# Numbering expert tiles by the group of their first row, and summing the weighted choices of fourteen token groups inside the expert stage

## The chip, the cores and the metric

The kernel runs on one core of one Trainium2 chip. The metric is the device time of one launch in microseconds (us); the number compared is the median of several runs. Engines are named as in the profile: PE is TensorE (PEld its weight loads), DVE is VectorE, ACT is ScalarE, POOL is GpSimd, SP is SyncE. DMA transfers are issued by SP, ACT and POOL, each into a queue of its own, and all are carried by the same 16 DMA engines.

## What is computed

The input x is 8 x 1024 tokens of 256 values (8192 rows). A first layer adds a recurrence over time to x; the change doesn't touch it. The second layer is a mixture of 15 experts, of which each token uses 3, plus one shared expert:

```python
scores = softmax(xt @ gate_w.T); topk_w, topk_idx = top_k(scores, 3)
topk_w = topk_w / (sum(topk_w) + 1e-20)
h = xt @ fc1_w[e].T + fc1_b[e];  xh, g = h[:256], h[256:]
yexp[e] = (gelu(g) * xh * geglu_mult[e]) @ fc2_w[e].T + fc2_b[e]
y  = sum over the 3 chosen e of topk_w * yexp[e]
ys = (gelu(gs) * xs * s_geglu_mult) @ s_fc2_w.T + s_fc2_b      # shared expert, 512 wide
x  = x + y + ys        # xt is the layer norm of x
```

All values are fp32.

## The kernel before, in words

The rows are handled as 16 **groups** of 512 tokens (GROUPS, GT = 4 rows to a partition). Three stages matter.

**Routing** (block at L1277, about 605 to 975 us). For each group: normalise, store the rows to `x_norm`, compute gate logits, pick the best three experts, and rank every choice among all choices of its expert (`choose`, `rank`, `rows`). Beside it the shared expert is computed for the ten groups `group_of[:10]` (G1), and its result is stored to `x_mid`. Group 14 and group 15 are dealt with in this order: 14 is the last of the ten. Each choice of an expert has a rank; ranks are cut into blocks of 128. For each group g and each of 8 blocks around the rank reached (a ring, RING_COLS = 8, so COLS = 15 x 8 = 120 columns), one-hot products (`hots`, `place`, L1630, L1634, L1374, L1419) put the numbers of the choices into `ids_placed[g]`. GpSimd multiplies the one-hots with the numbers (L1374).

At the end of routing, VectorE makes from the counts the **table**: `tile_table` (L1676 to L1683) counts how many tiles each expert needs and, in `owner`, which expert each tile belongs to; `blocks` (L1685) turns counts into block numbers; TensorE spreads these to the 120 columns (L1472, L1473); `tiles_of_blocks` (L1692 to L1706) makes the tile number of each (group, column) and then, for each group, a comparison of 208 tile numbers with it (`tile_hot`, L1706); TensorE multiplies `ids_placed[g]` by `tile_hot[g]` and adds the 16 groups up in one bank (L1478). Meanwhile VectorE makes the weights (L1763 to L1769). `read_ids` (L1709 to L1713) takes the bank to `ids`, the list of 128 choice numbers for each of the XT = 208 tiles. ScalarE then issues the last piece of w1 (L1549, after the products have read `ids_placed`, which lies in its place) and `b2` (L1551, after `ids`, since the one-hots lie in its place).

Tiles are numbered by expert: all tiles of expert 0, then those of expert 1, and so on. So the choices of any group are complete only when all tiles are done.

**Experts** (block at L1799, about 976 to 1620 us). All weights of the 15 experts lie in SBUF. At the start TensorE turns `owner` into a row (L1839) and VectorE makes `tile_expert` from it (L1934, L1937); then VectorE makes `tokens` from `ids` (L1939 to L1943), for which GpSimd waits before the first gather. For each of 208 tiles: GpSimd gathers 128 rows of `x_norm` (L1810, six tiles ahead); TensorE turns them (L1847), ScalarE copies (L1906); TensorE multiplies by w1 (L1858, the columns chosen by a register loaded from `tile_expert`); VectorE adds the bias (`hid`, L1950, `add_bias`); ScalarE gelu (L1913); VectorE multiplies (`glu`, L1958, `gate_glu`); TensorE turns it (L1867), ScalarE copies (L1925); TensorE multiplies by w2 (L1875); VectorE adds the bias (`ye`, L1964, `take_y`); GpSimd scatters the rows to `choice_out` (L1819), where each token has 4 places of 256 values, 3 of them used. The order on an engine is the order in which its program is written: VectorE runs `add_bias(j+1)`, `take_y(j-1)`, `gate_glu(j+1)`, in a hardware loop unrolled by 8. SyncE does nothing in this stage.

**Last stage** (block at L2012, about 1623 to 1775 us). The shared expert for the remaining six groups (G2), by the helper `shared_expert` (products L200, L210, L215, L225; VectorE L262, L271, L276), and for all 16 groups the sum of the three choices with their weights. SyncE loads for each group 1536 KB of choices (L2020) and for ten of them 512 KB of `x_mid` (L2024), in a ring of four, and stores ten groups (L2028); ScalarE loads `xa` (L166), GpSimd loads and stores `xm` (L171, L178). VectorE makes 192 sums of 128 x 256 (L2088), between the parts of the shared expert, in an order written out in `order`.

Of the kernel before, what the change touches and what calls it, by code (L numbers as in the profile page):

```python
# [12 lines left out]
ds = bass.ds  # L13
# [19 lines left out]
def model_kernel(nc, x, W_dt_t, b_dt, W_bc_t, A_log, D_param, gate_t, fc1_t, fc1_b, mult_t, fc2_t,  # L33
# [30 lines left out]
    with ExitStack() as ctx:  # L64
# [1070 lines left out]
        with ExitStack() as part:  # L1135
# [6 lines left out]
            owner = sb("owner", [P, 2])  # L1142
# [16 lines left out]
            over = arena_x[:, left:left + E * TILES].rearrange("p (e i) -> p e i", e=E)  # L1159
# [34 lines left out]
            step_f = sb("step_f", [P, TILES])  # L1194
            two_f = sb("two_f", [P, 2])
            counted = sb("counted", [P, E])
            n_tiles = sb("n_tiles", [P, E])
            tiles_to = sb("tiles_to", [P, E])
            past = sb("past", [P, 2, E])
# [32 lines left out]
            blocks_at = in_b2([GROUPS + 1], E)  # L1232
            first_block = in_b2([GROUPS + 1], COLS)
            ahead_f = in_b2([GROUPS], COLS)
            tile_of = in_b2([GROUPS], COLS)
            ring_no = in_b2([1], COLS)
            last_w1 = (W1N - 1) * W1P
# [37 lines left out]
            CONSTS = 14  # L1275
            EH = (E + 1) // 2
            with nc.Block() as block:  # L1277
# [44 lines left out]
                def _(pool):  # L1322
# [33 lines left out]
                    const(pool.iota(ints[:, 0:TILES], pattern=[[P, TILES]], base=0, channel_multiplier=0))  # L1356
                    const(pool.tensor_copy(step_f[:], ints[:, 0:TILES]))
                    rstds(2)
                    const(pool.iota(ints[:, 0:2], pattern=[[1, 2]], base=0, channel_multiplier=2))
                    const(pool.tensor_copy(two_f[:], ints[:, 0:2]))  # L1360
                    const(pool.iota(ints[0:E, 0:COLS], pattern=[[1, E], [0, RING_COLS]], base=0, channel_multiplier=-1))
                    const(pool.tensor_copy(same_expert, ints[0:E, 0:COLS]))
                    const(pool.tensor_scalar(lower_expert, same_expert, 0.0, None, ALU.is_gt))
                    const(pool.tensor_scalar(same_expert, same_expert, 0.0, None, ALU.is_equal))
# [15 lines left out]
                def _(pe):  # L1380
# [18 lines left out]
                    def rank(g, n_placed):  # L1399
# [72 lines left out]
                    pe.matmul(bank[0:COLS, 3, 0:GROUPS], same_expert, blocks_at[:, 0:GROUPS], start=True, stop=True)  # L1472
                    pe.matmul(bank[0:COLS, 3, GROUPS:GROUPS + 1], lower_expert, blocks_at[:, GROUPS:GROUPS + 1], start=True,  # L1473
                              stop=True).then_inc(blocks_spread, 1)
                    pe.wait_ge(out_kept, GROUPS)
                    for g in range(GROUPS):
                        pe.wait_ge(tiles_hot, g + 1)
                        pe.matmul(bank[:, 5, 0:XT], ids_placed[g], tile_hot[g], start=(g == 0), stop=(g == GROUPS - 1))\  # L1478
                          .then_inc(tile_hot_read, 1)
# [75 lines left out]
                def _(dve):  # L1555
# [44 lines left out]
                    def rows(g):  # L1600
# [5 lines left out]
                        if g == GROUPS - 1:  # L1606
                            dve.tensor_copy(counted[:], bank[:, 7, 96:96 + E])
                            dve.tensor_scalar(counts_at[:, GROUPS:GROUPS + 1], bank[0:E, 7, 65 + g:66 + g], float(P - 1), None,
                                              ALU.add)
# [66 lines left out]
                    def tile_table():  # L1676
                        table(dve.tensor_tensor(over, counted[:].unsqueeze(2).to_broadcast([P, E, TILES]),
                                                step_f[:].unsqueeze(1).to_broadcast([P, E, TILES]), ALU.is_gt))
                        table(dve.tensor_reduce(n_tiles[:], over, AX.X, ALU.add))
                        table(dve.tensor_tensor_scan(tiles_to[:], ones[:, 0:E], n_tiles[:], 0.0, ALU.mult, ALU.add))  # L1680
                        table(dve.tensor_tensor(past[:], two_f[:].unsqueeze(2).to_broadcast([P, 2, E]),
                                                tiles_to[:].unsqueeze(1).to_broadcast([P, 2, E]), ALU.is_ge))
                        table(dve.tensor_reduce(owner[:], past[:], AX.X, ALU.add))  # L1683

                    def blocks():  # L1685

                        counts_i = ints[0:E, 0:GROUPS + 1]
                        table(dve.tensor_copy(counts_i, counts_at))
                        table(dve.tensor_scalar(counts_i, counts_i, 7, None, ALU.logical_shift_right))
                        dve.tensor_copy(blocks_at, counts_i).then_inc(blocks_made, 1)  # L1690

                    def tiles_of_blocks():  # L1692

                        ahead_i = ints[0:COLS, 0:GROUPS]
                        dve.wait_ge(blocks_spread, 1)
                        table(dve.tensor_copy(first_block, bank[0:COLS, 3, 0:GROUPS + 1]))
                        table(dve.tensor_scalar(ahead_f, first_block[:, 0:GROUPS], -1.0, ring_no, ALU.mult, ALU.add))
                        table(dve.tensor_copy(ahead_i, ahead_f))
                        table(dve.tensor_scalar(ahead_i, ahead_i, RING_COLS - 1, None, ALU.bitwise_and))
                        table(dve.tensor_copy(ahead_f, ahead_i))  # L1700
# [304 lines left out]
            def place(g):  # L2005
                return order.index(g)
# [146 lines left out]
```

## Time and profile before

| | us |
|---|---|
| median of 3 runs | 1774.3 (1773.29 to 1775.87) |
| span of the profiled execution | 1775.4 |
| TensorE busy in it | 1511.1 (85%) |
| VectorE busy | 1156.5 (65%) |
| ScalarE busy | 863.1 (49%) |
| GpSimd busy | 998.7 (56%) |

A line of the timeline tells the start and the length of an instruction or of a run of like instructions (x12: twelve of them), its engine, line and operation, what it writes and reads, and in brackets how long its engine had been idle before it and what ended that. Lines with PE and the same number as PEld belong together: a product of fp32 values is two matmul instructions.

### The profile page before, as it was taken

How to read it: one execution, taken by the hardware profiler on the slowest of the kernel's cores; microseconds unless marked ns; L12 is line 12 of the kernel's file. 1: busy time of each engine (PE TensorE's matmuls, PEld its weight loads, DVE VectorE, ACT ScalarE, POOL GpSimd, SP SyncE). 2: the span in 40 equal slices, each digit the busy share in tenths (PEclk: the TensorE clock that was granted, in tenths of full speed). 3: DMA queues.
4: the chain of work that ended last, by engine and by line, in shares of the span. 5: the costliest groups of instructions: out<-in, count | busy, mean ns of one | idle time of the engine just before them, and what ended most of it. 6: DMA issues, size and time to landing. Idle time of an engine off the chain costs nothing. (4 is left out here: it accounts for less than half of the span.)

```text
span 1775.4 us, 25647 instructions
## 1 busy us (share of the span) xinstructions
PE 1511.1 (85%) x6172; PEld 963.2 (54%) x6172; DVE 1156.5 (65%) x2325; ACT 863.1 (49%) x1474; POOL 998.7 (56%) x850
## 2 busy tenths in 40 slices
PE   6893767676677499999897899999999999996997
PEld 3442445444445366666666566666666666663564
DVE  5665999999999656666766344444444444442698
ACT  6887999889898332222210334334333333432210
POOL 6886887888888222322222566666666666662000
PEclk9996887988889789999999899999999999998999
DMA  4333233332332254432132322222222222235895
GB/s 142 133 120 136 73 123 126 112 114 107 119 119 96 98 176 150 150 118 104 48 126 76 112 87 87 89 86 89 87 87 89 87 88 88 87 89 188 301 352 205
DMA packets 68446, 215.81 MB, mean 122 GB/s; under 512 B 13680, under 2 KB 14704, under 8 KB 68208
## 3 DMA queue, kind: packets, MB, share of 16 engines
q1 hardware_dynamic: 41520, 132.71, 20.8%
q0 software_dynamic: 21696, 60.84, 10.4%
q10 hardware_dynamic: 5120, 20.86, 3.3%
q8 instruction: 61, 1.00, 0.2%
q14 instruction: 49, 0.40, 0.1%
HBM read 147.78 MB, written 66.58 MB: 121 GB/s over the span
## 5 line engine op out<-in xcount | busy, mean ns | idle before, releaser
L1858 PE MATMUL bank<-arena_dt,xgT 128*128 x832 | 393.9, 596 | 0.1
L738 POOL TENSOR_TENSOR state<-arena_x,b_all 128x1024 f32<-128x1024 f32 x128 | 301.9, 2370 | 66.2 <-issue 63.7
L762 PE MATMUL bank<-ident,state 128*128 128x128 f32 x1024 | 200.5, 330 | 152.5 <-ACT scaled L675 71.7
L1950 DVE TENSOR_TENSOR hid<-bank,arena_x 128x512 f32<-128x512 f32 x208 | 143.9, 692 | 251.7 <-PE bank L1858 251.7
L1819 POOL DMA_INDIRECT choice_out<-ye,ids x208 | 205.9, 990 | 161.6 <-DVE ye L1964 158.3
L817 DVE TENSOR_TENSOR_SCAN state<-bank,state 128x1024 f32<-128x1024 f32 x128 | 291.5, 2278 | 5.0 <-POOL state L738 4.9
L762 PEld LDWEIGHTS bank<-ident,state 128*128 128x128 f32 x1024 | 156.4, 211 | 202.9 <-DVE state L817 116.1
L1810 POOL DMA_INDIRECT xg<-x_norm,tokens x208 | 203.0, 976 | 71.8 <-issue 60.9
L1925 ACT ACTIVATE gluT<-bank 128x256 f32<-128x256 f32 x208 | 80.0, 385 | 322.0 <-PE bank L1867 320.4
L1875 PE MATMUL bank<-arena_x,gluT 128*128 x832 | 213.9, 380 | 0.0
L1858 PEld LDWEIGHTS bank<-arena_dt,xgT 128*128 128x128 f32 x832 | 142.8, 192 | 100.8 <-issue 100.8
L1374 POOL TENSOR_TENSOR b<-b,choice_all 128x768 f32<-128x768 f32 x32 | 66.2, 2067 | 221.6 <-DVE b L1630 221.5
L827 DVE SCALAR_TENSOR_TENSOR y_acc<-bank,c_tok,y_acc 128x256 f32<-128x256 f32 x320 | 134.4, 469 | 25.8 <-PE bank L762 25.7
L666 ACT ACTIVATE bank<-tanh_z 128x1024 f32<-128x1024 f32 x128 | 131.6, 1029 | 39.2 <-DVE state L817 37.4
L1875 PEld LDWEIGHTS bank<-arena_x,gluT 128*128 128x128 f32 x832 | 141.9, 190 | 10.7
L1964 DVE TENSOR_TENSOR ye<-bank,b 128x256 f32<-128x256 f32 x208 | 88.4, 425 | 84.6 <-PE bank L1875 84.6
L660 ACT ACTIVATE tanh_z<-arena_dt,a_neg 128x1024 f32<-128x1024 f32 x128 | 139.3, 1137 | 0.1
L1508 ACT ACTIVATE sgel<-bank,sb 128x512 f32<-128x512 f32 x40 | 27.5, 687 | 210.1 <-PE bank L1429 210.1
L1867 PEld LDWEIGHTS bank<-ident,glu 128*128 128x128 f32 x416 | 58.5, 141 | 110.4 <-issue 106.9
L1913 ACT ACTIVATE act_g<-hid 128x256 f32<-128x256 f32 x208 | 86.7, 417 | 54.1 <-DVE hid L1950 54.1
L1906 ACT ACTIVATE xgT<-bank 128x256 f32<-128x256 f32 x208 | 79.8, 384 | 15.1 <-PE bank L1847 6.4
L1958 DVE TENSOR_TENSOR glu<-hid,act_g 128x256 f32<-128x256 f32 x208 | 86.3, 415 | 1.0 <-ACT act_g L1913 1.0
(210 smaller groups left out, 2439.6 us busy)
## 6 DMA issues: line engine op xcount, KB each, us to landing
b_all<-bc_rows SPq DMA_DIRECT2D x64, 512.0 KB, 3.6
arena_x<-choice_out SPq DMA_DIRECT2D x16, 1536.0 KB, 10.2
xin<-in_x SPq DMA_DIRECT2D x16, 512.0 KB, 3.6
x_skip<-xin SPq DMA_DIRECT2D x16, 512.0 KB, 2.6
y_acc<-x_skip SPq DMA_DIRECT2D x8, 1024.0 KB, 6.8
x_mid<-y_acc SPq DMA_DIRECT2D x8, 1024.0 KB, 6.5
arena_x<-x_mid SPq DMA_DIRECT2D x16, 512.0 KB, 5.0
x_norm<-arena_x SPq DMA_DIRECT2D x16, 512.0 KB
```

Source lines behind the costliest of these rows:

```text
L660: last = act.activation(tanh_z[:, k, :], dtT4[:, k, b, :], ACT.Tanh, scale=a_neg[:, k, n:n + 1])
L666: act.activation(decay(k), tanh_z[:, k, :], ACT.Exp, scale=DA_HALF / SHARP).then_inc(decay_made, 1)
L738: pool.tensor_tensor(state[j % STATES][:, :, here], gT[:, :, b, here], b_all[j % BUFS][:, here].unsqueeze(1).to_broadcast([P, KD, TH]), AL ...
L762: last = pe.transpose(bank[:, TURN + (BY_PE * j + q) % 2, i * D + k * P:i * D + (k + 1) * P], state[j % STATES][:, k, t // GT * CH + t % G ...
L817: dve.tensor_tensor_scan(h, decay(k), h, 0.0, ALU.mult, ALU.add).then_inc(scanned, 1)
L827: last = dve.scalar_tensor_tensor(y_acc[b % 2][:, t, :], bank[:, TURN + (BY_PE * j + q) % 2, i * D:(i + 1) * D], c_tok[:, b * TB + t, n:n ...
L1810: pool.indirect_dma_start(out=xg[c][:], out_offset=None, in_=x_norm, in_offset=bass.IndirectOffsetOnAxis(ap=tokens[:, j:j + 1], axis=0))\
L1819: pool.indirect_dma_start(out=choice_out, out_offset=bass.IndirectOffsetOnAxis(ap=ids[:, j:j + 1], axis=0), in_=ye[c][:], in_offset=None). ...
L1858: last = pe.matmul(bank[:, 2 + s, :], xgT[s][:, k, :], w1[:, k, ds(e_no * (2 * F), 2 * F)], start=(k == 0), stop=(k == KD - 1))
L1875: last = pe.matmul(bank[:, 6 + s, 0:D], gluT[s][:, k, :], w2[:, k, ds(e_no * D, D)], start=(k == 0), stop=(k == F // P - 1))
L1950: dve.tensor_tensor(hid[s][:], bank[:, 2 + s, :], b1[:, ds(e_no * (2 * F), 2 * F)], ALU.add).then_inc(hid_made, 1)
L1964: dve.tensor_tensor(ye[c % NB4][:], bank[:, 6 + c % 2, 0:D], b2[:, ds(e_no * D, D)], ALU.add)\
```

## The change

Tiles are numbered in the order of the group in which their first row lies, instead of by expert. `tile_table`, `owner` and what made `tile_expert` at the start of the experts go. Instead, `blocks` also computes where each expert's blocks begin and end in each group, TensorE spreads more of it, `tiles_of_blocks` has 21 small instructions instead of 6, and behind each tile product stands a second one with one row of output (`expert_at`), which gives the expert of each tile.

After `tiles_upto(g)` = min(208, 12(g+1) + 14) tiles, group g is complete. SyncE now loads, in the expert stage, the choices and the rows of `x_mid` of groups 0 to 13 by half groups (768 KB and 256 KB), and stores the sums. VectorE makes one weighted sum of 128 x 256 per tile, in tiles 34 to 201, at the end of its work for the tile; its loop is written out for all 208 tiles. The last stage sums only groups 14 and 15. The six shared-expert groups there stay, and their `xm` now already holds the choices, apart from group 15.

```diff
 # end of routing, TensorE
-                            pe.matmul(bank[:, 7, 96:96 + E], ones[:], seen[0][:, 0, :], start=True, stop=True)
...
-                    pe.matmul(bank[0:COLS, 3, 0:GROUPS], same_expert, blocks_at[:, 0:GROUPS], start=True, stop=True)
-                    pe.matmul(bank[0:COLS, 3, GROUPS:GROUPS + 1], lower_expert, blocks_at[:, GROUPS:GROUPS + 1], start=True,
+                    pe.matmul(bank[0:COLS, 3, FULL:FULL + 2 * GROUPS + 1], same_expert, blocks_at[:], start=True, stop=True)
+                    pe.matmul(bank[0:COLS, 3, BASE:BASE + GROUPS], upto_expert[:], blocks_at[:, FROM:FROM + GROUPS], start=True,
+                              stop=False)
+                    pe.matmul(bank[0:COLS, 3, BASE:BASE + GROUPS], lower_expert, blocks_at[:, TO:TO + GROUPS], start=False,
+                              stop=True)
+                    pe.matmul(bank[0:COLS, 3, EXPERT:EXPERT + 1], lower_expert, ones[0:E, 0:1], start=True,
                               stop=True).then_inc(blocks_spread, 1)
...
+                        pe.matmul(bank[:, 5, 0:XT], ids_placed[g], tile_hot[g], start=(g == 0), stop=(g == GROUPS - 1))
+                        pe.matmul(bank[0:1, 2, 0:XT], expert_at[:, g:g + 1], tile_hot[g], start=(g == 0),
+                                  stop=(g == GROUPS - 1)).then_inc(tile_hot_read, 1)
 # end of routing, VectorE
-                    def tile_table():
...
-                        table(dve.tensor_copy(counts_i, counts_at))
-                        table(dve.tensor_scalar(counts_i, counts_i, 7, None, ALU.logical_shift_right))
-                        dve.tensor_copy(blocks_at, counts_i).then_inc(blocks_made, 1)
+                        table(dve.tensor_copy(blocks_i[:, FULL:FULL + GROUPS], counts_at[:, 0:GROUPS]))
+                        table(dve.tensor_scalar(blocks_i[:, FROM:FROM + GROUPS + 1], counts_at, float(P - 1), None, ALU.add))
+                        table(dve.tensor_scalar(blocks_i[:], blocks_i[:], 7, None, ALU.logical_shift_right))
+                        dve.tensor_copy(blocks_at[:], blocks_i[:]).then_inc(blocks_made, 1)
...
+                        dve.tensor_copy(tile_expert[:], bank[0:1, 2, 0:XT])
                         dve.tensor_copy(ids[:], ids_f).then_inc(ids_kept, 1)
...
-                            tile_table()
 # experts, SyncE
+                    def load_half(n):
+                        g, h, c = n // 2, n % 2, n % 2
+                        if h == 0:
+                            for t in range(NB4):
+                                sp.wait_ge(ye_stored[t], 16 * len(range(t, tiles_upto(g), NB4)))
+                        wait(sp, added, ADDS * (n - 1))
+                        wait(sp, totals_stored[c], 16 * (n // 2))
+                        choices = choice_out[ds(g * GN * SLOTS, GN * SLOTS), :]
+                        sp.dma_start(y3_in[c][:], choices.rearrange("(p i k) d -> p i (k d)", i=GT, k=SLOTS)
+                                     [:, h * HALF:(h + 1) * HALF, 0:TOPK * D]).then_inc(choices_loaded[c], 16)
+                        sp.dma_start(total_in[c][:], half_rows(x_mid, g, h)).then_inc(totals_loaded[c], 16)
...
+                    def store_half(n):
+                        g, h, c = n // 2, n % 2, n % 2
+                        to = out_rows if g in group_of[:G1] else x_mid
+                        sp.wait_ge(added, ADDS * (n + 1))
+                        sp.dma_start(half_rows(to, g, h), total_in[c][:]).then_inc(totals_stored[c], 16)
...
+                    for n in range(1, 2 * BEHIND):
+                        load_half(n)
+                        store_half(n - 1)
 # experts, TensorE
-                    for s in range(2):
-                        last = pe.matmul(bank[0:1, 2 + s, 0:XT // 2], owner[0:XT // 2, s:s + 1],
-                                         ident[0:XT // 2, 0:XT // 2], start=True, stop=True)
-                    last.then_inc(owners_turned, 1)
 # experts, VectorE
-                    dve.wait_ge(owners_turned, 1)
...
+                    def add_choice(m):
...
+                        n, r = m // ADDS, m % ADDS
+                        k, i, c = r // HALF, r % HALF, n % 2
+                        if r == 0:
+                            dve.wait_ge(choices_loaded[c], 16 * (n // 2 + 1))
+                            dve.wait_ge(totals_loaded[c], 16 * (n // 2 + 1))
+                        if k > 0:
+                            dve.wait_ge(added, m - HALF + 1)
+                        onto = total_in[c][:, i, :]
+                        dve.scalar_tensor_tensor(onto, y3_in[c][:, i, k * D:(k + 1) * D],
+                                                 weight[:, n * HALF + i, k:k + 1], onto, ALU.mult, ALU.add).then_inc(added, 1)
...
+                    ADD_FROM = tiles_upto(0) + NB4
+                    for j in range(XT):
+                        if j + 1 < XT:
+                            add_bias(j + 1, j + 1)
+                        if j > 0:
+                            take_y((j - 1) % NB4, (j - 1) // NB4, j - 1)
+                        if j + 1 < XT:
+                            gate_glu(j + 1, j + 1)
+                        if 0 <= j - ADD_FROM < 2 * BEHIND * ADDS:
+                            add_choice(j - ADD_FROM)
 # last stage, VectorE
+                        if j == 1:
+                            dve.wait_ge(total_loaded, 16)
+                            add_choices(0, total)
                     for j in (G2 - 2, G2 - 1):
                         sh.add_out(dve, j, j % 2)
-                        done = upto(done, done + GT)
+                    dve.wait_ge(sh.acc_made, 2 * G2)
+                    add_choices(1, sh.xm[(G2 - 1) % 2][:])
```

In the last stage SyncE's part is then: load `total` and `y3` of groups 14 and 15, wait for the twelve sums of group 14, store it. The new `tiles_of_blocks` chains twelve instructions, each awaited by the next, on 120 partitions and 16 columns (the first reads 97 columns from the bank), with nine more between them that nothing waits for at once.

## Rows read from the trace of the kernel before

**Rows 1.** Busy us by engine, TensorE clock, DMA share, GB/s: expert stage.
```profile
1500.00:1600.00 100.00, 100.00 (x398) 61.56 (x397) 47.78 (x99) 39.12 (x99) 64.30 (x66) 1.00 0.28 86
```
**Rows 2.** Timeline, one tile of the expert stage, VectorE and GpSimd.
```profile
1561.00 0.69 DVE L1950 TENSOR_TENSOR hid<-bank,arena_x 128x512 f32<-128x512 f32 x1 [1.21 <-PE bank L1858]
...
1562.06 0.42 DVE L1964 TENSOR_TENSOR ye<-bank,b 128x256 f32<-128x256 f32 x1 [0.37 <-PE bank L1875]
...
1562.40 0.42 DVE L1958 TENSOR_TENSOR glu<-hid,act_g 128x256 f32<-128x256 f32 x1
...
1562.77 0.99 POOL L1819 DMA_INDIRECT choice_out<-ye,ids  x1 [0.75 <-DVE ye L1964]
...
1564.02 0.69 DVE L1950 TENSOR_TENSOR hid<-bank,arena_x 128x512 f32<-128x512 f32 x1 [1.20 <-PE bank L1858]
```
**Rows 3.** Busy us by engine, as in rows 1: the last stage, inside.
```profile
1700.00:1750.00 50.00, 50.00 (x158) 28.84 (x157) 47.87 (x100) 7.90 (x11) 2.17 (x5) 1.00 0.98 373
```
**Rows 4.** Timeline of the last stage: TensorE's waits, and the last sums.
```profile
1632.09 1.97 PE L200 MATMUL bank<-ident,xa_from 128*128 128x128 f32 x8 [3.81 <-DMA xa_from<-x_norm]
...
1749.33 7.07 PE L225 MATMUL bank<-sw,sglu_from 128*128 128x256 f32 x32
1757.42 7.15 PE L225 MATMUL bank<-sw,sglu_from 128*128 128x256 f32 x32 [1.02 <-DVE xm_from L276]
...
1765.62 5.09 DVE L2088 SCALAR_TENSOR_TENSOR xm_from<-arena_x,weight,xm_from 128x256 f32<-128x256 f32 x12
```
**Rows 5.** DMA issues from 1600 us on: count, KB each, median us to landing.
```profile
arena_x<-choice_out SPq DMA_DIRECT2D x16, 1536.0 KB, 10.2
arena_dt<-x_mid SPq DMA_DIRECT2D x10, 512.0 KB, 15.6
out<-arena_dt SPq DMA_DIRECT2D x10, 512.0 KB, 5.2
```
**Rows 6.** Timeline, end of routing: the table and the last group's one-hots.
```profile
952.31 3.69 PE L1443 MATMUL bank<-sw,sglu 128*128 128x256 f32 x16
...
952.56 1.14 DVE L1677 TENSOR_TENSOR arena_x<-counted,step_f 128x960 f32<-128x960 f32 x1
...
955.37 0.18 DVE L1683 TENSOR_REDUCE owner<-past 128x2 f32<-128x30 f32 x1
...
955.80 0.95 DVE L1630 TENSOR_TENSOR b<-b,slot_block 128x768 f32<-128x768 f32 x1
...
956.83 2.06 POOL L1374 TENSOR_TENSOR b<-b,choice_all 128x768 f32<-128x768 f32 x1 [6.54 <-DVE b L1630]
957.48 0.68 DVE L1660 TENSOR_TENSOR xm<-xm,bank 128x512 f32<-128x512 f32 x1
958.08 1.63 DVE L1630 TENSOR_TENSOR b<-b,slot_block 128x768 f32<-128x768 f32 x1
...
959.78 2.07 POOL L1374 TENSOR_TENSOR b<-b,choice_all 128x768 f32<-128x768 f32 x1 [0.89 <-DVE b L1630]
```
**Rows 7.** Timeline, end of routing: blocks spread, tile comparisons and products, ids.
```profile
963.47 0.38 PE L1472 MATMUL bank<-b 15*120 15x16 f32 x2
...
963.70 0.34 PE L1473 MATMUL bank<-b 15*120 15x1 f32 x2
964.08 0.17 DVE L1696 COPY b<-bank 120x17 f32<-120x17 f32 x1 [0.21 <-PE bank L1473]
...
965.46 3.89 DVE L1706 TENSOR_SCALAR b<-b 120x208 f32<-120x208 f32 x16
...
965.93 5.16 PE L1478 MATMUL bank<-b,arena_dt 120*128 120x208 f32 x28 [1.89 <-DVE b L1706]
...
973.02 0.37 DVE L1711 TENSOR_SCALAR b<-bank 128x208 f32<-128x208 f32 x1
```
**Rows 8.** Timeline, start of the experts: owner products and the first gather.
```profile
975.79 0.85 PE L1839 MATMUL bank<-ident,owner 104*1 104x104 f32 x4 [3.99 <-PEq L114]
...
978.53 1.26 POOL L1810 DMA_INDIRECT xg<-x_norm,tokens  x1 [2.46 <-DVE tokens L1943]
```

More of the change, by code:

```diff
@@ L1231, in model_kernel, with in_left @@
             counts_at = in_b2([GROUPS + 1], E)
[L1232 to L1235, printed above, removed]
             ring_no = in_b2([1], COLS)
+            FULL, FROM, TO, BASE, EXPERT = 0, GROUPS, GROUPS + 1, 2 * GROUPS + 32, 3 * GROUPS + 48
+            blocks_i = sb("blocks_i", [E, 2 * GROUPS + 1], I32)
+            ahead_i = sb("ahead_i", [COLS, GROUPS], I32)
+            left_at = [left]
+            def in_left(words, parts):
+                at = left_at[0]
+                left_at[0] += words
+                assert left_at[0] <= KD * TOK
+                return arena_x[0:parts, at:at + words]
+            blocks_at = in_left(2 * GROUPS + 1, E)
+            upto_expert = in_left(COLS, E)
+            spread_out = in_left(EXPERT + 1, COLS)
+            newest = in_left(GROUPS + 1, COLS)
+            (ahead_f, block_no, begun, has_begun, none_begun, to_newest, begins, first_at, tile_of, expert_at) = [
+                in_left(GROUPS, COLS) for _ in range(10)]
             last_w1 = (W1N - 1) * W1P
@@ new lines, in tiles_of_blocks @@
+                        table(dve.scalar_tensor_tensor(to_newest[:], to_newest[:], -1.0, has_begun[:], ALU.add, ALU.mult))
+                        dve.tensor_tensor(first_at[:], base, begun_at, ALU.subtract)
+                        table(dve.tensor_tensor(block_no[:], ahead_f[:], full, ALU.add))
+                        table(dve.tensor_tensor_scan(newest[:, 1:GROUPS + 1], none_begun[:], to_newest[:], 0.0, ALU.mult, ALU.add))
+                        dve.tensor_tensor(begins[:], block_no[:], begun_at, ALU.is_ge)
@@ new lines, in tiles_of_blocks @@
+                        table(dve.tensor_tensor(tile_of[:], first_at[:], block_no[:], ALU.add))
+                        dve.tensor_tensor(has_begun[:], block_no[:], begun_to, ALU.is_lt)
+                        table(dve.tensor_tensor(tile_of[:], tile_of[:], newest[:, 0:GROUPS], ALU.subtract))
+                        dve.scalar_tensor_tensor(expert_at[:], has_begun[:], spread_out[:, EXPERT:EXPERT + 1], begins[:],
+                                                 ALU.mult, ALU.mult)
+                        table(dve.tensor_tensor(tile_of[:], tile_of[:], begins[:], ALU.mult))
@@ L2093, in upto @@
-                    def upto(done, end):
-                        while done < end:
-                            n = min(2 if end - done <= 2 else GT, end - done)
-                            add_choices(range(done, done + n))
-                            done += n
-                        return done
-                    done = 0
+                                dve.wait_ge(summed[c][k - 1], GT)
+                            for i in range(GT):
+                                dve.scalar_tensor_tensor(
+                                    onto[:, i, :], y3[c][:, i, k * D:(k + 1) * D],
+                                    weight[:, (GROUPS - 2 + c) * GT + i, k:k + 1], onto[:, i, :], ALU.mult, ALU.add)\
+                                   .then_inc(summed[c][k], 1)
```

155 lines of the change are left out of this document (49 added, 106 removed).

## Prediction, made before the changed kernel was run

> **What bounds the kernel now.** I read first the busy time by stretch, then one tile of the expert stage in the timeline, then the last stage, and then, instruction by instruction, the hand-over from routing to the experts, because the edits lie in these three places. In a stretch of 100 us of the expert stage TensorE is busy for 100.00 us, VectorE for 47.8, GpSimd for 64.3, the DMA engines for 28% [rows 1]. The other stretches of that stage look the same. So the expert stage is as long as its TensorE work: from one `hid` to the next is 3.02 us, and 208 tiles of it are 628 us. In that period VectorE runs three instructions and then has nothing to do from 1562.82 to 1564.02, which is 1.20 us [rows 2]. The last stage is TensorE's too: 50.00 of 50 us are busy, though VectorE is nearly as full with 47.87 [rows 3]. What the last stage ends with is a short chain: the second product of group 14, the second product of group 15, its addition, twelve weighted choices, a store [rows 4].
>
> **Sums moved into the expert stage.** 14 groups x 4 rows x 3 choices = 168 `add_choice`, one per tile in tiles 34 to 201. Twelve of them in a row took 5.09 us [rows 4], 0.42 us each (0.48 us standing alone by their own duration). The 1.20 us gap takes it: 0.72 us are left, and the register load of the next expert number, which now comes behind it, fits, since between `hid` and `ye` (1561.69 to 1562.06) the same kind of load fits into 0.37 us [rows 2]. Nothing that TensorE or GpSimd waits for stands behind it in the same tile: `ye` and `glu` are issued before it. Cost taken: 0; from below 0 as well, because TensorE has no idle time there to give back. Without that cover it would cost 168 x 0.48 = 81 us.
>
> A row further back shows what could break the cover: a VectorE comparison with two tensors read from SBUF took 1.63 us while a GpSimd multiplication ran [rows 6], where its like in the same loop took 0.95 us. If every added sum were stretched by the same 0.68 us, it would take 1.16 us and the gap of 1.20 us would be full with the register load still to come. The DMA issues of GpSimd beside `glu`, which also reads two tensors from SBUF, show no such thing: `glu` is 0.42 us, the issue 0.99 us [rows 2]. I take 0. The Trainium skill (GPSIMD Engine Reference, Key points) says that GpSimd shares its SBUF interfaces with VectorE and contends with VectorE instructions that have two SBUF inputs. By that rule the added sums would be stretched as that comparison was, and the time would be between the forecast and the fourth rival; the rows of the expert stage, so far, do not bear it out for DMA issues.
>
> **The waits that come with them.** `add_choice` waits for SyncE's loads, and behind it on VectorE stands `hid` of the next tile, and with it everything. Half group n is needed at tile 34 + 6n; its buffer comes free after tile 33 + 6(n-2), and its scatters are awaited eight tiles before the need. So a load has seven tiles, 7 x 3.02 = 21 us. In that time the store of the half before in this buffer and both loads must land. In the crowded last stage the whole-group transfers take 10.2, 15.6 and 5.2 us [rows 5]; their halves are at most 5.1 + 7.8 + 2.6 = 15.5 us, and in the expert stage the engines are only 28% busy. Hidden, by at least 5 us. The added traffic is 35 MB over 168 tiles (507 us), 69 GB/s on top of 86 [rows 1]; gathers run six tiles ahead. Renumbering changes which expert a tile reads, not how much: all weights lie in SBUF and the column is a register before and after. Cost 0. The VectorE loop is now written out; TensorE's already was.
>
> **The last stage.** VectorE loses 168 of 192 sums. TensorE keeps every product and has no idle time inside, so only the end moves. TensorE's last product began 1.02 us after the one before it had ended, waiting for `xm`, which VectorE made late because of twelve sums ahead of it [rows 4]. These are gone: 1.0 us sooner. What follows (last addition, twelve sums of group 15, store) remains. I take -1.1 us; bounds -0.5 and -1.5. At its start TensorE waits for the second `xa` [rows 4]; its competitor, SyncE's queue, asks for 3.5 MB instead of 8 there, but one `y3` alone takes 10.2 us to land in this stage [rows 5], so the queue is busy all the time that `xa` is under way, in either kernel. I take 0, bounds -3.8 (that wait gone) and +0.3.
>
> **The hand-over, before the block products.** `tile_table` goes: VectorE from 952.56 to 955.55 [rows 6]. `blocks` has one small instruction more, 0.2 us. So the first half of the last group's comparisons is ready 2.8 us sooner. The second stands behind the addition L1660, which needs TensorE's product that ends at 956.0; it can begin at 956.15 instead of 957.48. The comparison L1630 behind it then runs 956.8 to 957.8 and no longer beside GpSimd's multiplication (which would be over at 956.1), GpSimd follows until 959.9 instead of 961.85, and TensorE after that. Saved: 1.98 us; bounds 1.3 (the addition's shift alone) and 2.8.
>
> **The block products and the small vectors.** Two more pairs of tiny products, each spaced 0.23 us: +0.46 us. `tiles_of_blocks` was six chained instructions from 964.08 to 965.46, 1.38 us [rows 7]. Now there are 21: twelve awaited ones at 0.21 to 0.29 (2.9 us in all) and nine that only take an issue slot, about 0.09 each: 3.7 us. +2.3 us; bounds +1.7 and +3.5 (every one at 0.23).
>
> **The tile products.** This is the largest term. Now 16 pairs of 208 columns run at 5.16 us / 28 = 0.184 us per instruction, 5.9 us in all [rows 7]. The change adds to each pair another pair with the same 208 columns for `expert_at`, with one column of weights. That a product with one weight column costs its moving columns is seen in L1839: four instructions of 104 columns, one weight column, 0.85 us at half clock [rows 8], 0.21 each. So TensorE needs 32 x 0.367 = 11.7 us. Before, it was done at 971.8, and VectorE's own chain (until 973.02) set `read_ids`, 7.56 us after its first comparison [rows 7]. Now TensorE is done 0.47 + 11.74 + 0.1 = 12.3 us after it. +4.7 us; bounds 0 (VectorE's chain still last) and +5.2. The copy to `tile_expert` adds 0.2 us.
>
> **The start of the experts.** The owner products and two vector instructions ahead of the first gather go. The gather was issued 2.74 us after L1839 began [rows 8]; what is left between is a 0.31 us list and three instructions, 1.7 us, so it is 1.1 us sooner. But it then meets the load of `b2` in full; I take -0.7, bounds -1.1 and 0.
>
> **Sum.** -1.98 + 0.46 + 2.3 + 4.7 + 0.2 - 0.7 = +5.0 at the first expert tile, 0 in the expert stage, -1.1 at the end: **+3.9 us**. The profiled span is 1775.4 us, the median of the runs 1774.3; all terms are differences, so I add them to the median: **1778.2 us**.
>
> **Rivals.**
> First, the other side: *the one-column products hide*. If a pair with one weight column cost no more than 0.06 us, VectorE's comparisons (3.89 us for 16, 0.243 each [rows 7]) would remain the pace and the chain at 973.02 the last; the 4.7 us fall to nearly 0, and the sum is -0.8: 1773.5 us. For it: the weight load is tiny. Against: L1839. Chance 0.13.
> Second, *the second `xa` comes sooner*, because SyncE asks for less. The most is the 3.81 us that TensorE waits [rows 4]: 1774.4 us. Against: the queue is still not empty up to then. Chance 0.13.
> Third, *both*, with the full 2.8 us of `tile_table`: 1773.5 - 3.8 - 0.8 = 1768.9 us. Chance 0.06.
> Fourth, *VectorE's sums stall the experts*: by loads that need more than 21 us, or by sums that are stretched beyond the gap. It decides from the first microsecond over: each of 28 halves then pays it; at 1 us each this is 1778.2 + 28 = 1806 us. Chance 0.07.
> The forecast keeps 0.61.
>
> **How the numbers follow.** A measurement of this kernel can tell about 0.2% from no change, that is 3.5 us, so slower begins at 1777.8 us, inside my forecast's own range of 1776.0 to 1780.5 (from the bounds of the block vectors, the tile products and the hand-over). Of its 0.61 I put 0.48 above the line and 0.13 below. Slower: 0.48 + 0.07 = 0.55. Same: 0.13 + 0.13 + 0.13, less 0.02 for a first rival that falls beyond: 0.37. Faster: 0.08. The range 1773.0 to 1783.0 us takes in the first two rivals and leaves out the third and fourth and some edges.
>
> **What would show it.** In the profile after: tile period still 3.02 us with VectorE at about 64% in it; an added sum starting right behind `glu` and `hid` following TensorE as now; no wait of VectorE on SyncE's loads; 64 tile products over some 11.7 us with `read_ids` right behind them; the first expert product some 5 us later than 984.2; the last two products of the last stage without the 1.02 us between them. It would be wrong if the tile products take 6 us, if VectorE shows waits for `y3_in`, or if TensorE's wait of 3.81 us at the start of the last stage is gone.

## The result and the profile after

| | us |
|---|---|
| changed kernel, median of 4 runs | 1801.6 (1794.1 to 1803.0) |
| kernel before, median of 4 runs | 1774.8 |
| ratio | 1.0138, 95% interval 1.0113 to 1.0162 |
| forecast | 1778.2, range 1773.0 to 1783.0 |

The change makes the kernel 27 us slower; the forecast had the sign and a seventh of the size (+3.9 us). The page of the changed kernel:

```profile
span 1800.3 us, 25376 instructions
PE 1537.8 (85%) x6202; PEld 969.5 (54%) x6202; DVE 1153.6 (64%) x2333; ACT 863.1 (48%) x1474; POOL 998.7 (55%) x847
```

TensorE is busy for 27 us more than before (1511.1), with 30 instructions more. Where they lie is seen in the timeline of the end of routing, which answers to [rows 6, 7] (line numbers are those of the changed kernel: L1634 is the comparison, L1664 the addition, L1376 GpSimd's multiplication, L1717 the tile comparisons, L1483 the tile products, L1484 the one-row products, L1722 `read_ids`):

```profile
957.54 0.94 DVE L1634 TENSOR_TENSOR b<-b,slot_block 128x768 f32<-128x768 f32 x1
...
960.67 0.69 DVE L1664 TENSOR_TENSOR xm<-xm,bank 128x512 f32<-128x512 f32 x1 [1.38 <-PE bank L1444]
...
961.28 0.95 DVE L1634 TENSOR_TENSOR b<-b,slot_block 128x768 f32<-128x768 f32 x1
...
965.99 0.39 PE L1473 MATMUL bank<-arena_x,b 15*120 15x33 f32 x2
...
970.44 3.65 DVE L1717 TENSOR_SCALAR b<-b,arena_x 120x208 f32<-120x208 f32 x15
970.91 1.03 PE L1483 MATMUL bank<-b,arena_dt 120*128 120x208 f32 x2 [3.93 <-DVE b L1717]
971.87 0.85 PE L1484 MATMUL bank<-b,arena_x 120*1 120x208 f32 x2
972.65 1.06 PE L1483 MATMUL bank<-b,arena_dt 120*128 120x208 f32 x2
...
998.47 0.85 PE L1484 MATMUL bank<-b,arena_x 120*1 120x208 f32 x2
...
999.43 0.37 DVE L1722 TENSOR_SCALAR b<-bank 128x208 f32<-128x208 f32 x1 [20.93 <-PE bank L1484]
```

The 32 pairs of products take from 970.91 to 999.3, that is 28.4 us, 1.78 us per group, and VectorE sits idle for 20.93 us until they are done. Busy time by stretch, in the columns of [rows 1], tells why (the third number from the end is the granted clock, 1.00 being 2.4 GHz and 0.50 being 1.2 GHz):

```profile
964.00:968.00 4.00, 2.46 (x20) 2.29 (x20) 1.16 (x8) 0.00 (x0) 0.37 (x1) 1.00 0.00 0
968.00:972.00 4.00, 1.09 (x3) 0.58 (x4) 3.69 (x23) 0.00 (x0) 0.00 (x0) 0.85 0.01 4
972.00:976.00 4.00, 4.00 (x10) 1.17 (x8) 3.52 (x12) 0.00 (x0) 0.00 (x0) 0.50 0.00 0
996.00:1000.00 4.00, 3.32 (x8) 0.88 (x7) 0.53 (x2) 0.00 (x0) 0.00 (x0) 0.50 0.00 0
```

The clock falls after TensorE has waited 3.93 us for the longer vector chain, and it stays at half for all of the products, although TensorE is busy without a gap. The kernel before shows such a fall too, in the stretches just ahead of [rows 7]:

```profile
956.00:960.00 4.00, 0.96 (x5) 0.99 (x5) 4.00 (x5) 0.00 (x0) 2.28 (x2) 0.81 0.24 99
960.00:964.00 4.00, 3.92 (x26) 3.48 (x24) 0.81 (x2) 0.00 (x0) 1.85 (x1) 0.76 0.08 32
```

There TensorE waited 3.04 us for GpSimd, the clock went to 0.50 at about 958.5 us and was back at about 962, 1.5 us before the first block product.

The expert stage, answering to [rows 1, 2]: one stretch of 100 us, and one tile.

```profile
1500.00:1600.00 100.00, 100.00 (x398) 61.65 (x397) 61.19 (x133) 39.10 (x99) 65.14 (x67) 1.00 0.50 166
```

And VectorE's instructions in one tile:

```profile
1202.74 0.42 DVE L2003 TENSOR_TENSOR ye<-bank,b 128x256 f32<-128x256 f32 x1 [0.39 <-PE bank L1920]
...
1203.08 0.41 DVE L1997 TENSOR_TENSOR glu<-hid,act_g 128x256 f32<-128x256 f32 x1
1203.41 0.48 DVE L2016 SCALAR_TENSOR_TENSOR total_in<-y_in,weight,total_in 128x256 f32<-128x256 f32 x1
...
1204.68 0.69 DVE L1989 TENSOR_TENSOR hid<-bank,arena_x 128x512 f32<-128x512 f32 x1 [0.78 <-PE bank L1903]
```

The added sum (L2016) stands right behind `glu`, VectorE idles 0.78 us before the next `hid`, and TensorE is busy for 100 of 100 us. The DMA share went from 0.28 to 0.50.

Start of the experts and the last stage, answering to [rows 4, 8]:

```profile
1004.08 1.26 POOL L1859 DMA_INDIRECT xg<-x_norm,tokens  x1 [1.32 <-DVE tokens L1982]
...
1011.79 3.63 PE L1903 MATMUL bank<-arena_dt,xgT 128*128 x4
...
1658.51 1.94 PE L200 MATMUL bank<-ident,xa_from 128*128 128x128 f32 x8 [1.21 <-ACT xaT_from L245]
...
1775.49 13.98 PE L225 MATMUL bank<-sw,sglu_from 128*128 128x256 f32 x64
...
1790.22 5.09 DVE L2103 SCALAR_TENSOR_TENSOR xm_from<-arena_x,weight,xm_from 128x256 f32<-128x256 f32 x12
```

By these marks the difference of the two spans, 24.9 us, divides as follows (each line a difference of two starts in each profile):

| piece | before | after | difference | forecast |
|---|---|---|---|---|
| up to the last shared `fc1` of routing | 943.5 | 948.0 | +4.5 | 0 |
| to the first block product | 20.0 | 18.0 | -2.0 | -2.0 |
| to the first tile comparison | 2.0 | 4.4 | +2.5 | +2.8 |
| to `read_ids` | 7.6 | 29.0 | +21.4 | +4.7 |
| to the first expert product | 11.2 | 12.4 | +1.2 | -0.5 |
| expert stage, to the last `ye` | 632.2 | 632.0 | -0.1 | 0 |
| to the end | 159.0 | 156.5 | -2.5 | -1.1 |

The first line can't be put down to the change by one profile each: 3.6 of its 4.5 us lie between the first and the last shared `fc1` of routing, and there kernels whose code is the same took from 307.6 us (e5) to 313.7 us (e2). The clock dips near 855 us for a shorter or a longer time in each profile. Three profiles of the code before took 308.0 to 310.1 us there, so whether the change makes the long dip more frequent is not shown.

### The profile page after: what moved, and what is told of

Its sections match the earlier page's. It is cut to its first block and busy times, and to the rows that moved or that the text cites. A ratio compares the mean times of both kernels' runs of the same rounds, so it can differ in the third digit from the quotient of the medians.

```text
span 1800.3 us, 25376 instructions
## 1 busy us (share of the span) xinstructions
PE 1537.8 (85%) x6202; PEld 969.5 (54%) x6202; DVE 1153.6 (64%) x2333; ACT 863.1 (48%) x1474; POOL 998.7 (55%) x847
## 5 line engine op out<-in xcount | busy, mean ns | idle before, releaser
L1376 POOL TENSOR_TENSOR b<-b,choice_all 128x768 f32<-128x768 f32 x32 | 66.2, 2068 | 222.3 <-DVE b L1634 222.3
L1892 PE MATMUL bank<-ident,xg 128*128 128x128 f32 x416 | 79.8, 274 | 11.5 <-DMA xg<-x_norm,tokens 11.2
L772 PE MATMUL bank<-scaled,ident 128*128 128x512 f32 x128 | 86.9, 769 | 2.7 <-DVE y_acc L836 2.7
```

## The experiments

The ratio of each run is to the kernel before, measured beside it; its median was 1775.2 us beside e1 to e4, 1778.7 us beside e5 to e8 and 1775.8 us beside e9 and e10. Medians of runs from different rounds are therefore compared by their ratios, and details by the profiles.

Two theories for the clock. **GAP**: the idle time ahead of the products takes the clock away, whatever follows. **NARROW**: the one-row products keep it low, and full products would bring it back.

**e1, without the one-row products.**
```diff
-                        pe.matmul(bank[0:1, 2, 0:XT], expert_at[:, g:g + 1], tile_hot[g], ...).then_inc(tile_hot_read, 1)
-                        dve.tensor_copy(tile_expert[:], bank[0:1, 2, 0:XT])
+                        dve.tensor_scalar(tile_expert[:], number[0:1, :], float(E - 1), None, ALU.min)
```


> The changed kernel without its 16 one-row products (expert_at); tile_expert is filled from the list of tile numbers instead, so the experts chosen are not the right ones and the output is not the reference's; every other instruction stays. In the changed kernel 32 pairs of tile products took 28.4 us at a granted clock of 0.50, after TensorE had been idle for 4.0 us. Theory GAP (the idle time ahead of the products took the clock away, whatever they are): the 16 remaining pairs still run at 0.50, some 0.44 us per instruction, 13 to 14 us, and the kernel takes about 1787 us. Theory NARROW (products with one column of weights keep the clock low; full products bring it back): the clock returns within a few of the remaining products, they take 7 to 9 us, and the kernel takes about 1781 us.

Measured: 1779.9 us, ratio to before 1.0018 (1.0000 to 1.0036).
```profile
960.00:964.00 4.00, 0.43 (x5) 0.35 (x4) 3.12 (x22) 0.00 (x0) 0.00 (x0) 0.95 0.00 0
964.00:968.00 4.00, 3.64 (x11) 3.57 (x12) 4.00 (x17) 0.00 (x0) 0.00 (x0) 0.50 0.01 4
968.00:972.00 4.00, 4.00 (x18) 3.93 (x17) 3.21 (x7) 0.00 (x0) 0.00 (x0) 0.70 0.00 0
```
The clock fell all the same and came back in the middle of the remaining products, which took 8.8 us in all. So GAP is right about the fall, and the return is as NARROW expected it. From the first comparison to `read_ids` it is 9.42 us instead of 28.99: 19.6 of the 21.4 us that this piece had grown by come with the second products.

**e2, the second product as wide as the first.**
```diff
-                        pe.matmul(bank[0:1, 2, 0:XT], expert_at[:, g:g + 1], tile_hot[g], ...
+                        pe.matmul(bank[:, 2, 0:XT], expert_at[:, g:g + 1].to_broadcast([COLS, P]), tile_hot[g], ...
```


> The changed kernel with the column expert_at repeated into 128 columns of weights, so that the second product of each pair fills the whole array and writes 128 equal rows, of which the first is read. Same number of products and of moved columns. Theory GAP: nothing changes, 28 us at 0.50, about 1801 us. Theory NARROW: the clock returns to 1.00 within the first products, the 64 instructions take 12 to 17 us, and the kernel takes 1786 to 1790 us.

Measured: 1783.7 us, ratio 1.0045 (1.0030 to 1.0061).
```profile
968.00:972.00 4.00, 3.29 (x10) 3.20 (x11) 3.95 (x17) 0.00 (x0) 0.00 (x0) 0.58 0.02 4
972.00:976.00 4.00, 4.00 (x24) 4.00 (x23) 3.61 (x8) 0.00 (x0) 0.00 (x0) 0.99 0.00 0
```
128 times the arithmetic, and 18 us less time (NARROW had expected 1786 us at the least). The same wait of 3.93 us, the same fall; but the clock is back 3.3 us after the first product, where with one column it was not back after 28 us.

**e3, TensorE kept busy in the wait.**
```diff
+                    for _ in range(5):
+                        pe.matmul(bank[:, 1, :], ident[:], sw1[:, 0, 0:512], start=True, stop=True)
                     pe.wait_ge(out_kept, GROUPS)
```


> The changed kernel with five idle products of 512 columns (ten instructions, 4.3 us at full clock) issued in the 4.0 us in which TensorE waits for the vector chain ahead of the tile products; their result is not read. Theory GAP: the clock stays at 1.00, the 64 instructions take 11.7 us, and the kernel takes about 1785 us. Theory NARROW: the clock falls while the pairs run, they take 20 us or more, and the kernel takes 1793 us or more.

Measured: 1785.7 us, ratio 1.0057 (1.0038 to 1.0076). The clock reads 1.00 in every stretch from 956 to 984 us, so one-row products do not take it away. But one group takes 0.99 us, not 0.73:
```profile
966.78 0.62 PE L1485 MATMUL bank<-b,arena_dt 120*128 120x208 f32 x2
967.33 0.51 PE L1486 MATMUL bank<-b,arena_x 120*1 120x208 f32 x2
967.77 0.62 PE L1485 MATMUL bank<-b,arena_dt 120*128 120x208 f32 x2
```
All 16 take 15.9 us. Neither theory had that: at full clock too the products cost 4 us more than forecast. It was a second error under the first.

**e4, the added product alone, in the kernel before.**
```diff
                         pe.matmul(bank[:, 5, 0:XT], ids_placed[g], tile_hot[g], ...)
+                        pe.matmul(bank[0:1, 2, 0:XT], owner[0:COLS, 0:1], tile_hot[g], ...)
```


> The kernel before with one added one-row product of 208 columns behind each tile product (weights: one column of owner), result not read. TensorE idles 1.9 us ahead of them there and the clock was 1.00. Theory GAP: the clock stays at 1.00, the 64 instructions take 11.7 us instead of 5.9, some 4.3 us of which show at the end of the chain: about 1779 us. Theory NARROW: the clock falls during the products, they take 20 to 28 us, and the kernel takes 1788 to 1796 us.

Measured: 1788.5 us, ratio 1.0069 (1.0034 to 1.0103), single runs from 1782 to 1801 us.
```profile
960.00:964.00 4.00, 2.11 (x11) 1.82 (x10) 1.97 (x10) 0.00 (x0) 0.00 (x0) 0.50 0.00 0
...
972.00:976.00 4.00, 4.00 (x11) 1.26 (x10) 0.00 (x0) 0.00 (x0) 0.00 (x0) 0.50 0.00 0
976.00:980.00 4.00, 4.00 (x17) 1.54 (x16) 0.00 (x0) 0.00 (x0) 0.00 (x0) 0.95 0.00 0
```
The products took 21.4 us, so the numbers are NARROW's, but the mechanism is neither theory's: the clock had fallen to 0.50 at about 956 us, after the 3.04 us of waiting for GpSimd that the kernel before has too, it was still low at the first product (963.97), and it came back after 12 us of pairs. So one-row products can end at full clock; when, differs. The added product alone costs from 7 to 26 us by the single runs.

**e5, the same products sorted by width**, eight full ones and then their eight one-row ones, twice, on top of e3.
```diff
-                    for g in range(GROUPS):
-                        pe.wait_ge(tiles_hot, g + 1)
-                        pe.matmul(bank[:, 5, 0:XT], ids_placed[g], tile_hot[g], ...)
-                        pe.matmul(bank[0:1, 2, 0:XT], expert_at[:, g:g + 1], tile_hot[g], ...
+                    for half in range(2):
+                        of_half = range(half * GROUPS // 2, (half + 1) * GROUPS // 2)
+                        for g in of_half:
+                            pe.wait_ge(tiles_hot, g + 1)
+                            pe.matmul(bank[:, 5, 0:XT], ids_placed[g], tile_hot[g], ...)
+                        for g in of_half:
+                            pe.matmul(bank[0:1, 2, 0:XT], expert_at[:, g:g + 1], tile_hot[g], ...
```


> The kernel of e3 (changed, with products in the idle time, clock at 1.00) with the 32 pairs in another order: eight full products, then their eight one-row products, and the same again; weights of 128 and of one column change 3 times instead of 31. In e3 a group's two pairs took 0.99 us, in e2, where both were 128 columns wide, 0.70 us. Theory SWITCH (a change of the width of the weights costs time between products, 0.14 us each): the 64 instructions take 11.5 to 12 us instead of 15.9, the kernel 1781 us. Theory LENGTH (a one-row product is simply slow, whatever stands before it): they take 15 to 16 us as in e3, the kernel 1785 us.

Measured: 1780.7 us, ratio 1.0028 (1.0008 to 1.0048).
```profile
967.28 2.98 PE L1487 MATMUL bank<-b,arena_dt 120*128 120x208 f32 x16
970.19 2.97 PE L1489 MATMUL bank<-b,arena_x 120*1 120x208 f32 x16
```
SWITCH holds: 2.9 us for sixteen instructions of either width, 0.18 each, and all 64 in 11.8 us. Sorted, they cost what the forecast had said; alternating, 4.1 us more. It is not that the two products write to two banks in turn: in e2 and e6 they do so as well, and a group takes 0.70 us.

**e6, e2 and e3 together.** On top of e2:
```diff
+                    for _ in range(5):
+                        pe.matmul(bank[:, 1, :], ident[:], sw1[:, 0, 0:512], start=True, stop=True)
                     pe.wait_ge(out_kept, GROUPS)
```


> e2 and e3 together: the second product 128 columns wide, and TensorE kept busy before. Both theories of the clock expect 1.00 throughout; what is asked is whether the two gains add: 64 instructions in 11.3 us (e2 took 12.7 with a low start, e3 15.9), end of the kernel at about 1781 us.

Measured: 1781.7 us, ratio 1.0013 (0.9995 to 1.0032). From the first comparison to `read_ids` 12.39 us, against 12.78 in e5, 13.73 in e2 and 16.82 in e3. The two gains don't add: from 28.99 us, e2 saves 15.3 and e3 12.2, both together 16.6. Each of them already takes away most of the time at half clock, so what wide products add to a full clock is 4.4 us (the changes of width), and what a busy wait adds to wide products is 1.3 us.

**e7, no second product at all**, and e3's five products in the wait. The expert's number travels with the choice numbers (`add_code` runs on GpSimd, once per group). The one-row products go, and with them the fourth block product and two small vector instructions (not shown below):
```diff
+                    def add_code(g):
+                        first = ids_placed[g][:, 0:1]
...
+                        pool.tensor_scalar(filled[:], first, 0.0, None, ALU.is_gt).then_inc(coded, 1)
...
+                        pool.tensor_tensor(filled[:], filled[:], code[:], ALU.mult).then_inc(coded, 1)
...
+                        pool.tensor_tensor(first, first, filled[:], ALU.add).then_inc(coded, 1)
...
-                        dve.tensor_copy(tile_expert[:], bank[0:1, 2, 0:XT])
+                        table(dve.tensor_scalar(tile_expert[:], ids[0:1, :], 16, None, ALU.logical_shift_right))
+                        table(dve.tensor_scalar(ids[0:1, :], ids[0:1, :], 65535, None, ALU.bitwise_and))
+                        table(dve.tensor_scalar(tile_expert[:], tile_expert[:], E - 1, None, ALU.min))
```


> A version without any second product: the expert's number times 65536 is added by GpSimd to the first slot of each column of ids_placed during routing (three instructions on 120 values per group), travels through the tile product with the choice number and is taken apart by shift and mask behind read_ids; products in the idle time as in e3. The output is the reference's. If the products are what made the change slow, TensorE needs 5.9 us for them and VectorE's chain (7.5 us from the first comparison) is the end again: 9.3 us sooner than e3's profile of 1781.6 us, less 0.5 us for taking the number apart: about 1773 us in a profile, 1 to 2 us under the kernel before. If something else in the change costs as much, it stays at 1780 us or more.

Measured: 1773.4 us, ratio 0.9974 (0.9957 to 0.9990): 0.1 to 0.4% under the kernel before, and the lowest median of all.
```profile
966.77 3.89 DVE L1735 TENSOR_SCALAR b<-b,arena_x 120x208 f32<-120x208 f32 x16
967.88 5.09 PE L1502 MATMUL bank<-b,arena_dt 120*128 120x208 f32 x28
...
974.34 0.37 DVE L1740 TENSOR_SCALAR b<-bank 128x208 f32<-128x208 f32 x1
```
7.57 us from the comparison to `read_ids`, as before the change (7.56). With the pieces of the table above, its profile beside that of before has the hand-over at -2.0 us, the vector chain +2.0, the start of the experts +1.0, the expert stage 0 and the end -3.8: a gain of 2.7 us, of which the spans show 1.4, as its routing took 1.3 us longer.

**e8, e7 without the products in the wait.**
```diff
-                    for _ in range(5):
-                        pe.matmul(bank[:, 1, :], ident[:], sw1[:, 0, 0:512], start=True, stop=True)
                     pe.wait_ge(out_kept, GROUPS)
```


> e7 without the products in the idle time. Theory GAP: the clock falls in the 4 us ahead of the tile products as it did in e1, the 32 instructions take 9 us instead of 6, VectorE's chain still hides part of that, and it is 1.5 to 3 us slower than e7. If the idle time did not matter for so few products, it equals e7.

Measured: 1775.7 us, ratio 0.9986 (0.9967 to 1.0004). The clock fell to 0.50 at about 970 us after a wait of 3.70 us and was back at 973, the products took 7.6 us (not 9), and `read_ids` came 8.13 us after the comparison instead of 7.57. GAP again, at 0.6 us in the profile; the medians are 2.2 us apart, but their intervals overlap.

**e9, the kernel before with two products in its own wait.**
```diff
+                    for _ in range(2):
+                        pe.matmul(bank[:, 1, :], ident[:], sw1[:, 0, 0:512], start=True, stop=True)
                     pe.wait_ge(out_kept, GROUPS)
```


> The kernel before with two idle products of 512 columns (1.7 us) in the 1.9 us in which TensorE waits ahead of the tile products; result not read. It asks whether e7 is faster than the kernel before by the moved sums or only by the added products. In the profile of before the clock was 1.00 at that place already, so I expect no difference: within 1 us of the kernel before, and e7 stays about 2 us or more below it. If the added products are the whole gain of e7, this run is as fast as e7.

Measured: 1776.1 us, ratio 0.9996 (0.9976 to 1.0017). No gain, but the run does not answer its question. The clock was not at 1.00 when the added products ran:
```profile
960.00:964.00 4.00, 4.00 (x14) 2.72 (x13) 1.87 (x9) 0.00 (x0) 0.00 (x0) 0.50 0.00 0
964.00:968.00 4.00, 4.00 (x14) 2.95 (x13) 4.00 (x16) 0.00 (x0) 0.00 (x0) 0.69 0.02 4
```
It had fallen at about 956 us, after 3.03 us of waiting for GpSimd, as in e4, and came back at about 966.5. So the two products took 3.78 us instead of 1.7 and held the tile products up: `read_ids` came 8.38 us after the comparison instead of 7.56. The intervals of e9 and e7 overlap too. That e7 wins by the moved sums is argued from its pieces (the end of the kernel is 3.8 us shorter) and not shown by this run.

**e10, e7 without the moved sums and their transfers.**
```diff
-                @block.sync
-                def _(sp):
-                    def load_half(n):
...
-                    def store_half(n):
...
-                        if 0 <= j - ADD_FROM < 2 * BEHIND * ADDS:
-                            add_choice(j - ADD_FROM)
```


> e7 without the 168 weighted sums in the expert stage and without SyncE's loads and stores for them; the output lacks the choices of 14 groups. It prices the moved work by itself. If the sums lie under TensorE, as the prediction says, the expert stage keeps its 632.2 us from the first product to the last ye and the kernel equals e7 within 1 us. If the sums or the 35 MB of traffic cost something, it is faster by just that; 1 to 2 us would come from the six gathers at the start at most.

Measured: 1773.9 us, ratio 0.9980 (0.9958 to 1.0001), the same as e7.
```profile
1500.00:1600.00 100.00, 100.00 (x399) 61.69 (x399) 48.32 (x100) 39.11 (x101) 64.34 (x66) 1.00 0.28 88
```
The expert stage takes 631.45 us there and 632.21 in e7. The moved sums cost at most 0.8 us, and that is no more than profiles with all the sums differ by: the stage takes 631.66 us in e6 and 631.75 in e5.

## Why the prediction was wrong

**The step that failed is "the tile products".** It had 0.367 us for every pair, taken from [rows 7], and so 11.7 us for 32. They took 28.4. Two things were in that row and not in the step. First, it was a row at clock 1.00, behind an idle time of 1.89 us; the change lengthens the vector chain ahead of the products, the idle time became 3.93 us, and the clock fell. I had priced the longer chain (+2.8 forecast, +2.5 measured) for what it delays, and not for what it does to TensorE, though the forecast named both parts next to each other. And the trace of the kernel before had the warning, the clock at 0.50 after a wait of 3.04 us; that it was back at [rows 7] was luck of that profile, for in e4 and e9, whose code is the same up to there, it was not. At 1.2 GHz with alternating widths a group takes 1.78 us against 0.99 at 2.4 GHz (e3): 12.6 us. Second, L1839 has the right price for a one-row product, 0.21 us for 104 columns at half clock, but all four of its instructions are of one width. Alternating costs 0.99 against 0.73 us per group: 4.1 us. Together 16.7 us, which is what the step missed (21.4 - 4.7). That the clock fell because TensorE had nothing to do is shown by e3, e5, e6, e7 and e10: with products in the wait it stayed at 1.00 in all five, and without them it fell in all four profiles of the longer chain (changed kernel, e1, e2, e8). When it came back differs over six profiles: with wide weights it was back 3.3 us (e2), 3.6 (e8) and 6.0 us (e1) after the first product and after 8 us of busy time in e9, with alternating ones after 12.4 us (e4) or not in 28.4.

The Trainium skill (TensorE: Matmul & The Clock Gate, HAM oscillation) tells of a kernel whose matmul bursts start at the half clock after each long wait; the fall after 3.93 us here agrees, and this is the rule that should have stood as a rival. The Trainium skill (the same page, Part 1: The HAM clock gate) has the clock come back once the engine has been busy for a short while; after the fall here it was busy for 28.4 us at 0.50, so for these products that does not hold as it stands.

**The hand-over** was right: -2.0 forecast, -2.0 measured, and by the mechanism told (L1664 waits for TensorE for 1.38 us, the comparison behind it takes 0.95 instead of 1.63 us). But -2.0 is against a profile in which the clock was back in time. In e4 and e9 the first block product came 21.3 us after the last shared `fc1` and not 20.0; in the nine profiles with the changed hand-over it was 18.0. So the change saves 2.0 to 3.4 us here, by the clock.

**The start of the experts** had the wrong sign: +1.2 instead of -0.5. The gather is issued 0.9 us sooner after `read_ids`, 4.65 instead of 5.51 us, but then waits longer for its data: 7.71 us from its issue to the first expert product, against 5.68. The load of `b2` was said to meet it; it landed in 9.5 us against 8.4. The last piece of w1 (960 KB), which waits for the tile products, is nearer to the gather too: issued 4.7 us ahead of it, before 6.7. That these loads are the cause is argued and was not tried by itself, and the size is doubtful: in e4 and e9, where nothing was changed at this place, the piece from `read_ids` to the first expert product took 12.2 and 11.5 us, against 11.2 in the profile of before and 12.4 after.

**The expert stage** was right: period, place of the sum, no wait of VectorE on a load, 632.0 us; e10 prices the sums at under 1 us. The contention of GpSimd and VectorE that the prediction weighed did not show: the 168 sums took 0.48 to 0.54 us each with the scatter's issue beside them, and that issue took 0.99 us as before. The half loads of choices landed in 5.0 us of the 21 that they had.

**The last stage** gave -2.5 instead of -1.1. The 1.02 us between the last products are gone as forecast (64 instructions in one row, 24.8 instead of 26.1 us to the end). The other 1.0 us is at the start: TensorE reaches its first shared product 16.4 us after the last `ye` instead of 17.5, because the second `xa` lands sooner. TensorE's wait for it, 3.81 us before, is gone (1.21 us are left, and they end with ScalarE's copy), though the first `xa` lands 1.6 us later. The prediction had put this term at 0 and had named the end of that wait as a sign of being wrong, and the sign came true. It was the second rival, true in part: it had 3.8 us as its most.

**The rivals**: "the one-row products hide" was wrong, they did the opposite. The fourth, slower, had the right size (1806 us) and the wrong mechanism, so it counts as a miss too. Where both faults are removed (e5: clock kept, products sorted), the forecast sum +3.9 stands beside a ratio of 1.0028, that is +5 us with an interval from 1.4 to 8.5. Part of that agreement is luck, since the start of the experts and the last stage missed in opposite ways (+1.7 and -1.4 us in the table).

Left open: why alternating widths cost 0.13 us per change, what exactly decides when the clock returns (12 us of one-row pairs in e4, not in 28 in the changed kernel; 3.3 to 8 us with wide weights), and why the clock's dip near 855 us is longer in some runs.

## What to carry to other kernels

A duration of a matmul is worth nothing without the clock of its row and the idle time ahead of it: whoever makes a chain longer that TensorE waits for must price the products behind it at half clock as well. Small extra products between full ones can be the dearest way to move 208 numbers; put the value into operands that travel anyway (e7: TensorE needs 5.8 us again for all tile products, as before the change, instead of 28.4), or else sort them by width or widen them. And the work moved into a stage where another engine is full was free here (under 1 us), but won little either, 2.5 us at the end, since the stage that it left was bound by the same engine.

## What the hardware showed that was not expected

- A product with 128 equal columns of weights is cheaper beside others of 128 than one with a single column: 0.70 us per group (e2, at full clock) against 0.99 (e3).
- TensorE busy for 28.4 us without a gap and a granted clock of 0.50 throughout; with the wide product it was 1.00 after 3.3 us, under otherwise equal conditions.
- Up to the block products e4 and e9 have the code of the kernel before, and all three waited about 3.04 us for GpSimd. In one the clock was low for 3.4 us behind it, in the others still when the block products ran.
- Nearly doubling the DMA share of a stage (0.28 to 0.50) did not slow the gathers and scatters enough to show: its 208 tiles took 632.0 us against 632.2.
